# Row maxima of the last 64 queries: one block of 128 partitions for two heads instead of two blocks of 64

**Profile.** How to read it: one execution, slowest core, us unless ns; L and a number is a source line. 1 busy time by engine, 2 the same in 40 slices (tenths; PEclk the granted TensorE clock), 3 DMA queues, 4 the chain that set the end, 5 groups by cost and what they waited for, 6 DMA issues and landing times. The chain is left out here.

```text
span 5345.5 us, 109237 instructions
## 1 busy us (share of the span) xinstructions
PE 4621.0 (86%) x42956; PEld 1664.4 (31%) x42956; DVE 4160.2 (78%) x4691; ACT 3543.1 (66%) x7169; POOL 629.7 (12%) x1092
## 2 busy tenths in 40 slices
PE   8898986599999989999998999999899999965466
PEld 3443433133333233333332333333233333321122
DVE  5555555799989979998997999899799989964511
ACT  3344332188788878888887887887788788742133
POOL 2222222010010010001001000100110010012100
PEclk9999998599999989999998999999899999987688
DMA  3222122200010010001001000100100010024233
GB/s 108 67 67 71 57 66 73 62 12 8 6 36 10 6 32 12 8 6 37 8 6 34 10 8 6 38 8 6 34 10 8 6 38 8 6 66 140 67 104 100
DMA packets 168439, 194.27 MB, mean 36 GB/s; under 512 B 53452, under 2 KB 128380, under 8 KB 167036
## 3 DMA queue, kind: packets, MB, share of 16 engines
q1 hardware_dynamic: 167940, 187.49, 12.6%
HBM read 105.18 MB, written 81.36 MB: 35 GB/s over the span
## 5 line engine op out<-in xcount | busy, mean ns | idle before, releaser
L776 DVE TENSOR_REDUCE part_max<-max_scores 128x2 f32<-128x1024 f32 (+5 forms) x3208 | 3340.8, 1103 | 326.7 <-PE max_scores L740 229.5
L892 ACT ACTIVATE probs<-scores 128x512 f32<-128x512 f32 (+4 forms) x6272 | 3000.7, 538 | 610.6 <-PE scores L922 509.7
L946 PE MATMUL out_acc<-probs,v_keys 128*32 128x256 f32 (+2 forms) x23424 | 1788.0, 377 | 0.0
L740 PE MATMUL max_scores<-k_rows,q_rows 48*128 48x512 bf16 (+5 forms) x6416 | 1188.0, 370 | 216.5 <-DVE part_max L776 144.2
L922 PE MATMUL scores<-q_rows,k_rows 50*128 50x512 bf16 (+4 forms) x6272 | 1211.2, 354 | 88.2 <-ACT probs L892 44.0
L872 POOL TENSOR_SCALAR_AFFINE_SELECT probs<-probs 128x256 f32<-128x256 f32 (+1 forms) x832 | 336.1, 404 | 3485.6 <-ACT probs L892 3483.2
L740 PEld LDWEIGHTS max_scores<-k_rows,q_rows 48*128 48x128 bf16 (+1 forms) x6416 | 314.2, 94 | 1363.5 <-DVE part_max L776 860.5
L946 PEld LDWEIGHTS out_acc<-probs,v_keys 128*32 128x32 f32 x23424 | 462.8, 108 | 741.5 <-issue 621.3
L922 PEld LDWEIGHTS scores<-q_rows,k_rows 50*128 50x128 bf16 x6272 | 459.7, 94 | 424.6 <-ACT probs L892 237.7
L507 DVE SCALAR_TENSOR_TENSOR gated<-gate,x_pad 128x448 f32<-128x448 f32 x252 | 260.9, 1073 | 68.9 <-ACT gate L475 55.9
L446 PE MATMUL token_ps<-gated,w_sb 128*128 128x448 f32 x504 | 234.7, 556 | 33.0 <-DVE gated L507 33.0
(11 more groups left out here) (119 smaller groups left out, 1966.1 us busy)
## 6 DMA issues: line engine op xcount, KB each, us to landing
q_terms_dram<-q_st SPq DMA_DIRECT2D x174, 112.0 KB
q_rows<-q_terms_dram SPq DMA_DIRECT2D x180, 96.0 KB, 2.2
v_keys<-v_blocks_dram SPq DMA_DIRECT2D x18, 832.0 KB, 9.1
v_blocks_dram<-v_st SPq DMA_DIRECT2D x26, 512.0 KB, 3.4
k_rows<-k_terms_dram SPq DMA_DIRECT2D x36, 306.0 KB, 6.6
k_terms_dram<-k_st SPq DMA_DIRECT2D x174, 56.0 KB
x_in<-in_x SPq DMA_DIRECT2D x5, 1568.0 KB, 6.2
h_dram<-h SPq DMA_DIRECT2D x28, 224.0 KB, 2.0
```

What stands on the lines that cost most here:

```text
L740: last = nc.tensor.matmul(max_scores[0:m, n % M_RING, v, 0:keys], q_rows[rows, g, op[3], q0:q0 + m], k_rows[rows, (u // BU) % STEP_B, g, k ...
L776: nc.vector.tensor_reduce(part_max[0:m, u % 2, i, :, p, c], max_scores[0:m, n % M_RING, :, 0:keys], AX_X, ALU.max).then_inc(max_used, 1)
L892: nc.scalar.activation(probs[0:keys, k % P_RING, s, o:width[t]], scores[0:keys, (GH * k + s) % S_RING, o:width[t]], ACT.Exp, scale=float(H ...
L946: last = nc.tensor.matmul(out_acc[VW * s:VW * s + VW, lo:hi], v_keys[0:keys, u // BU, g, j, v * VW:(v + 1) * VW], probs[0:keys, k % P_RING ...
```

**Old kernel.**

| | us |
|---|---|
| three runs, lowest / median / highest | 5335.45 / 5339.56 / 5346.69 |
| the profiled execution, its own time | 5347.1 |
| its span from the first to the last instruction | 5345.5 |
| busy in the span: PE / DVE / ACT / POOL | 4621.0 / 4160.2 / 3543.1 / 629.7 |

**Computes.**

```
h = _L0_tok_ref(x, W1, b1, W2, b2, W3, b3)          # 3x3 unfold, gate, project
h = jnp.concatenate([h, txt], axis=1)               # 3136 + 128 = 3264 tokens
h = h + _L0_attn_ref(_layernorm(h), Wq, Wk, Wv, Wo)
h = h + _L0_ffn_ref(_layernorm(h), ...)             # routed feed-forward

# in _L0_attn_ref: 8 query heads, 4 key heads, head size 8, rotary
scores = jnp.einsum('bhqd,bhkd->bhqk', q, k) / jnp.sqrt(8.)
scores = scores + causal                            # -inf above the diagonal
attn = jax.nn.softmax(scores.astype(jnp.float32), axis=-1)
out = jnp.einsum('bhqk,bhkd->bhqd', attn, v)
```

**Modification.** The operations of the last 64 queries are made for both `p` at once. The function `packed(t, i)` is true for that block alone. There PE makes four products of 64 queries each: those of query head 0 go to partitions 0 to 63 of the two banks, those of query head 1 to partitions 64 to 127. DVE then reduces 128 partitions in one instruction, and what it finds for head 1 stands in the lower half of `part_max`. So a unit of the last tile has 45 of these operations instead of 52, and since the plan spreads them evenly, the others of the unit move too. The transposition takes all 128 partitions, but of the fourth block only the columns of `p` = 0, and the rows come out in another arrangement: DVE copies twice, and SP writes them with four transfers instead of two. The counts of the semaphores are worked out by `copies_by` and `rows_by`.

```diff
             t = unit(u)[1]
-            MAX_OPS[u] = [(u, i, c, p) for i in range(-(-width[t] // P)) for c in range(key_chunks(t, i)) for p in range(2)]
+            MAX_OPS[u] = [(u, i, c, p) for i in range(-(-width[t] // P)) for c in range(key_chunks(t, i))
+                          for p in range(1 if packed(t, i) else 2)]
...
-                    m = min(P, width[t] - i * P)
-                    last = nc.tensor.transpose(turned[:, i * P:i * P + m],
-                                               max_split[0:m, u % 2, i].rearrange("p a h -> p (a h)"),
-                                               ident[0:m, 0:m])
+                    split = max_split[:, u % 2, i]
+                    if packed(t, i):
+                        last = nc.tensor.transpose(turned[0:MAX_PARTS * GKV, i * P:(i + 1) * P],
+                                                   split[:, :, 0:GH:2].rearrange("p a v -> p (a v)"), ident)
+                    else:
+                        last = nc.tensor.transpose(turned[:, i * P:(i + 1) * P],
+                                                   split.rearrange("p a h -> p (a h)"), ident)
...
-            for v in range(GKV):
+            heads = [(v, p, HALF * p) for p in range(2) for v in range(GKV)] if packed(t, op[1]) else [(v, op[3], 0) for v in range(GKV)]
+            for v, p, to in heads:
                 rows = slice(HALF * v, HALF * v + HEAD_ROWS)
-                last = nc.tensor.matmul(max_scores[0:m, n % M_RING, v, 0:keys], q_rows[rows, g, op[3], q0:q0 + m],
+                last = nc.tensor.matmul(max_scores[to:to + m, n % M_RING, v, 0:keys], q_rows[rows, g, p, q0:q0 + m],
                                         k_rows[rows, (u // BU) % STEP_B, g, k0:k0 + keys], start=True, stop=not diagonal)
...
-                    nc.vector.tensor_copy(max_rows[:, u % 2, 0:width[t]], turned[:, 0:width[t]]).then_inc(rows_copied, 1)
-                    dve.wait_ge(rows_copied, u - base + 1)
+                    w = width[t] // P * P
+                    nc.vector.tensor_copy(max_rows[:, u % 2, 0:w], turned[:, 0:w]).then_inc(rows_copied, 1)
+                    if w < width[t]:
+                        nc.vector.tensor_copy(max_rows[0:MAX_PARTS * GKV, u % 2, w:w + P],
+                                              turned[0:MAX_PARTS * GKV, w:w + P]).then_inc(rows_copied, 1)
+                    dve.wait_ge(rows_copied, copies_by(u, base))
...
                 _, m, _, keys, _ = geometry(op)
+                if packed(t, i):
+                    m = P
...
-                sp.dma_start(q_rows[HEAD_ROWS + part:P:HALF, g, :, begin[t]:begin[t] + width[t]],
-                             max_rows[part * GH:(part + 1) * GH, u % 2, 0:width[t]]).then_inc(rows_set[u % 2], 16)
+                to = q_rows[HEAD_ROWS + part:P:HALF, g, :, begin[t]:begin[t] + width[t]]
+                sp.dma_start(to[:, :, 0:whole],
+                             max_rows[part * GH:(part + 1) * GH, u % 2, 0:whole]).then_inc(rows_set[u % 2], 16)
+                if whole < width[t]:
+                    sp.dma_start(to[:, :, whole:],
+                                 max_rows[part * GKV:(part + 1) * GKV, u % 2, whole:whole + P]).then_inc(rows_set[u % 2], 16)
```

More of the change, by code:

```diff
@@ L683, in unit, with packed @@
             return UNITS[u % NU]
+        def packed(t, i):
+            return begin[t] + (i + 1) * P > S
         MAX_OPS = {}
@@ L744, in maximum_products @@
                 for half in range(m // HALF):
-                    for v in range(GKV):
+                    for v, p, to in heads:
                         rows = slice(HALF * v, HALF * v + HALF)
-                        last = nc.tensor.matmul(max_scores[0:m, n % M_RING, v, keys - m + HALF * half:keys],
+                        last = nc.tensor.matmul(max_scores[to:to + m, n % M_RING, v, keys - m + HALF * half:keys],
                                                 masks_sb[rows, 1 + 2 * half, 0:m],
@@ L767, in maximum_reductions @@
                     if u >= base + 2:
-                        dve.wait_ge(rows_set[u % 2], 16 * MAX_PARTS * ((u - base) // 2))
+                        dve.wait_ge(rows_set[u % 2], rows_by(u - 2, base))
                     turned = max_scores[0:MAX_PARTS * GH, n % M_RING, 0].bitcast(BF16)
-                    nc.vector.tensor_copy(max_rows[:, u % 2, 0:width[t]], turned[:, 0:width[t]]).then_inc(rows_copied, 1)
-                    dve.wait_ge(rows_copied, u - base + 1)
+                    w = width[t] // P * P
[4 more added lines that the diff above has]
+                    dve.wait_ge(rows_copied, copies_by(u, base))
                     nc.vector.sem_inc(max_used, 1)
@@ L794, in maximum_reductions, with copies_by, rows_by @@
                                         ALU.subtract).then_inc(split_ready, 1)
+        def copies_by(u, base):
+            return sum(2 if unit(n)[1] == QT - 1 else 1 for n in range(base, u + 1))
+        def rows_by(u, base):
+            return 16 * MAX_PARTS * sum(2 if unit(n)[1] == QT - 1 else 1 for n in range(base, u + 1) if n % 2 == u % 2)
         def maximum_rows(sp, u, base):
             g, t = unit(u)
-            sp.wait_ge(rows_copied, u - base + 1)
+            sp.wait_ge(rows_copied, copies_by(u, base))
+            whole = width[t] // P * P
             for part in range(MAX_PARTS):
-                sp.dma_start(q_rows[HEAD_ROWS + part:P:HALF, g, :, begin[t]:begin[t] + width[t]],
-                             max_rows[part * GH:(part + 1) * GH, u % 2, 0:width[t]]).then_inc(rows_set[u % 2], 16)
+                to = q_rows[HEAD_ROWS + part:P:HALF, g, :, begin[t]:begin[t] + width[t]]
[4 more added lines that the diff above has]
+                                 max_rows[part * GKV:(part + 1) * GKV, u % 2, whole:whole + P]).then_inc(rows_set[u % 2], 16)
         with nc.Block(no_gpsimd_drain=True) as block:
@@ L820, in _ @@
                 sp.wait_ge(rest_in, 16 * (BU - AHEAD) * Q_LOADS)
-                for half in range(2):
-                    sp.wait_ge(rows_set[half], 16 * MAX_PARTS * (AHEAD // 2))
+                for u in range(LAST - 2, LAST):
+                    sp.wait_ge(rows_set[u % 2], rows_by(u, NU))
         clear_step()
@@ L854, in _ @@
                         sp.wait_ge(o_stored[r], 16 * GH * len(range(r, NU, O_RING)))
-                    for half in range(2):
-                        sp.wait_ge(rows_set[half], 16 * MAX_PARTS * (NU // 2))
+                    for u in range(LAST - 2, LAST):
+                        sp.wait_ge(rows_set[u % 2], rows_by(u, AHEAD))
                     sp.wait_ge(next_loaded, 16 * (NU - len(unit_loaded)) * Q_LOADS)
@@ L915, in score_pair @@
                         if u >= AHEAD and k == first_step[u] and p == 0:
-                            pe.wait_ge(rows_set[u % 2], 16 * MAX_PARTS * ((u - AHEAD) // 2 + 1))
+                            pe.wait_ge(rows_set[u % 2], rows_by(u, AHEAD))
                         for v in range(GKV):
```

**Estimate beforehand.** DVE was taken to bound tile 6's stretches, with PE nearly level. Eight stretches at 10.4 us each give 83 us, so 5264 us against the profiled execution and 5257 us for the median; range 5230 to 5292 us.

**Outcome.** Change in run time: -1.3%.

The changed kernel takes 5274.47 us in the median of four runs (5272.81 to 5275.56), the kernel before 5342.29 us (5335.45 to 5346.69). The ratio is 0.9874, with a 95% interval from 0.9857 to 0.9891: 1.26% less, about 68 us. Forecast were 83 us. The span of the profiled execution went from 5345.5 to 5274.0 us, 71.5 us less.

A forecast was written before the change was run, and what follows sets the result against it.

The forecast's parts named there:

- the main forecast: Whole kernel: 5257 us, 1.6% less, with 5235 to 5272 around it; chance 0.72.
- rival 1: PE's packed products: two pairs run one after the other, gain only 47 to 63 us, 5277 to 5292 us; chance 0.12.
- What bounds it: Tile 6's maxima stretches: DVE limits, busy 114.95 of 117.70 us, with PE nearly level right behind.
- What is removed on DVE: Tile 6's reductions: half of 28 per stretch go, 14.9 us each, 119 us for eight, the largest possible gain.
- The second copy: DVE's copies after the transposition: 541 ns instead of 369 per unit, 0.35 us more in a stretch.
- The four products: PE's packed products: all four run side by side, so a packed operation costs what one of 64 queries does.
- Rivals 1, 3 and 4: Packed products run in pairs (0.12), singly with 0.11 us each (5371 us, 0.05), or singly without it (5334 us, 0.05).
- What it moves: Steps of tile 6's stretches: fewer hold three operations; gain 10.4 us a stretch, the middle of two sums.
- The sum by steps: Per stretch: 6.5 us from 512-column steps, 1.8 and 0.9 from 448-column steps, less 0.35 for copies: 8.9 us.
- The one from above: Per stretch: DVE's remaining 100.4 us of work plus 5.4 us idle is 105.8 instead of 117.70, a gain of 11.9.
- Rival 2: Tile 6's stretches: all of DVE's saved time comes back, 116 us, 5224 us; chance 0.04.
- The transfers: SP's queue: two more transfers for each of 16 units, 504 ns each, 16 us in all, hidden by eight steps' cover.

The follow-up runs named there:

- one_stationary: Changed kernel with the last 64 queries of both heads loaded side by side, so a packed operation is one 128-query product per key head: 5267.84 us, 0.9866 of before.
- reductions_short: Changed kernel, but in units of tile 6 every reduction looks at only the first 64 keys of its chunk, PE's work unchanged: 5248.25 us.
- reduced_twice: Changed kernel, but DVE reduces each packed slot twice, PE's order and the plan unchanged: 5417.82 us.
- reductions_and_products_short: Changed kernel with tile 6's reductions on 64 keys and its maxima products, apart from the diagonal, also on 64 keys: 5206.65 us.
- spread_by_cost: Changed kernel, but in all units the plan spreads operations by what each costs DVE instead of evenly: 5308.52 us, 0.9941 of before.
- masks_too: Changed kernel with both heads' last queries side by side and the packed block's mask products also made for 128 queries: 5274.27 us, 0.9866 of before.

**Why the prediction came out as it did.**

The direction, the place and the mechanism were right, and the time lies in the range; the gain was forecast at 83 us and is 68 by the runs, 71.5 by the traces. The time of 5274 us lies 2 us above the band given to the main forecast (5235 to 5272) and just below that of rival 1 (5277 to 5292); the time alone would hardly have told the two apart, PE's timeline does.

*What bounds it.* Right. DVE and PE are level; the short reductions showed that PE's 2.24 us lies directly behind DVE's 2.26. PE's wait for a reduction in front of its products shrank from 144.2 to 114.5 us.

*What is removed on DVE.* 112 instructions, as forecast. The packed ones cost no more than the ones of 64 partitions (1217 ns for the group of 1024 columns). The work fell by 13.8 us in a stretch instead of 14.6: the durations of DVE's instructions add up to 15.3 us less, but they overlap by 6.3 us where it was 7.9.

*The second copy.* Right: 335 + 202 ns, where 337 + 204 were worked out.

*The four products.* Side by side was right, 0.41 us for four, and `one_stationary` showed the cause of the 0.11 us for the shape. Rivals 1, 3 and 4 needed the scores 0.57 us or more behind the packed products, and they start 0.34 us behind. The Trainium skill ("TensorE: Matmul & The Clock Gate", section "Part 3: Packing small matmuls") states that a load of weights overlaps with products under way only where the groups of rows differ. That doesn't hold for this case: the second pair uses the rows of the first, and all four loads are over 0.11 us after the first of them began, while the products, from 1354.84 us on, are under way for 0.41.

```profile
1354.83 0.11 PEld L750 LDWEIGHTS max_scores<-k_rows,q_rows 48*64 48x64 bf16 x4 [0.41 <-issue]
```

*The step that failed* is the choice in the last paragraph but one of "What it moves". Two sums stood there, 8.9 us by steps and 11.9 us from above by DVE's work and the idle time of the stretch of tile 5, and I took their middle, 10.4. The sum by steps was the measured one, 8.9. The one from above let DVE's idle time stay at 5.4 us in a stretch of 106; it is 8.4 in 113.8. Packed operations that slow PE to 2.46 us a step are a small part of that: with the queries side by side it is still 8.0 us (112.91 less 104.91). The rest goes with steps that need less of DVE without getting as much shorter, such as the one with a single operation above, 2.08 us with DVE at 1.77.

*Within the sum by steps* the hit on 8.9 is partly luck. The steps with three operations came out as priced: 6.4 us for those of 512 columns (6.5 were forecast; nine steps lost their third operation and gave 7.9, two others got one and cost 1.5) and 1.7 us for the two of 448 (1.8). The three steps of 448 columns with a single operation were to give 0.31 us each, down to ACT's busy time of 1.96, 0.9 together; they gave 0.3: they take 2.08 to 2.20 us where they took 2.11 to 2.29. PE's timeline in such a step shows a limit that I hadn't named:

```profile
1394.97 0.60 PE L950 MATMUL scores<-q_rows,k_rows 50*128 50x448 bf16 x2
1395.51 0.59 PE L974 MATMUL out_acc<-probs,v_keys 128*32 128x224 f32 x8
1396.03 0.39 PE L750 MATMUL max_scores<-k_rows,q_rows 48*128 48x512 bf16 x2
```

From the scores to L750 it is 1.06 us with no maximum in that half. The pair of scores takes 0.60 instead of 0.35 us: its second product starts late. By the order of the code it needs a slot that an exponential frees, and the trace puts the wait of its load down to one:

```profile
1395.21 0.09 PEld L950 LDWEIGHTS scores<-q_rows,k_rows 50*128 50x128 bf16 x1 [0.15 <-ACT probs L920]
```

No run of its own tries that. What made up for the missing 0.6 us stands in no term of the sum: the three steps with two operations behind the single one got shorter by 0.5 us together, since DVE is no longer late there, and the 0.35 us subtracted for the copies can't be found in the steps around them. One of them, before and after:

```profile
1401.54:1403.80 2.26, 2.19 (x28) 0.69 (x24) 2.26 (x3) 1.96 (x4) 0.00 (x0) 1.00 0.02 7
```

```profile
1396.70:1398.78 2.08, 2.08 (x28) 0.72 (x24) 2.08 (x3) 1.95 (x5) 0.00 (x0) 1.00 0.03 8
```

*Rival 2* (all of DVE's time comes back) is off by 39 us by the traces, DVE's 110.6 less the span's 71.5, and `reductions_short` shows why.

*The transfers.* Hidden, as forecast: in the changed kernel the four transfers of the first unit of tile 6 are issued by 1365.4 us, and the first step that reads the rows begins at 1376.8.

*The clock.* It stayed at 1.00 in all stretches but one of the changed kernel, where it was 0.995. `reduced_twice`, which bunches reductions, lost it in all eight (0.90 to 0.93); but `reductions_and_products_short`, which bunches nothing, lost some of it in six (0.97 and 0.98).

**What to carry over.**

Where several engines are level within a few per cent, work out the gain of a faster one step by step of the loop, with the next engine's round as the floor. Here that sum was nearer than the one from busy time, 8.9 against 11.9 us with 8.9 measured, though two of its errors cancelled. Half of this gain came from the plan, which spread the remaining operations evenly: taking work out of a queue without closing the gap is worth half as much, and a plan that bunches the same work costs more than it weighs. Where two small products replace one, look at the shape of the tile on TensorE too: laying the operands side by side beforehand removed a price for each change of shape, 0.9 us in a stretch, too little for the times to show.

**What the runs showed of the hardware.**

Four products on quarters of the array (two groups of rows, two of columns, two into each bank on different partitions) run side by side: 0.41 us for four, 0.40 for two.

A change between products of 128 and of 64 columns cost 0.11 us in each packed operation: 2.46 against 2.25 us for a step with two. The load on DVE had no part in it: with reductions of 64 keys it was still 2.47. In the other direction, from 128 to 64 columns, it was 0.07 us (0.18 against 0.11 behind a product of 192 columns).

The granted clock of TensorE fell to half in the middle of busy stretches, behind steps in which PE stood still for parts of a microsecond: 0.50 over 16 us in `reduced_twice`, after waits of 0.34 and 0.96 us; means of 0.70 and 0.73 over two steps in `spread_by_cost`, after waits of 0.54 and 0.81 us. What it cost there: 3.96 us for a step that takes 2.24 at the full clock, and 0.7 us in each of two steps. Which waits bring it about isn't shown by these runs; steps with waits of 0.44 to 0.58 us for the split went by in the changed kernel and in `masks_too` at 1.00.
